# A two-layer recurrent kernel on one core: a new hand-written order of turns on all five engines

## The chip, the cores and the metric

The kernel runs on one core of a Trainium2 chip. The metric is the device time of one execution in microseconds (us). The engines are TensorE (PE in the rows; PEld is its weight load), VectorE (DVE), ScalarE (ACT), GpSimd (POOL) and SyncE (SP), which issues the transfers. All data are float32 unless a row says bf16.

## The reference

The input is x, 8 sequences of 256 tokens with 128 channels. Two layers are computed, each of the same form: x + attention(layernorm(x)) * silu(feed-forward(layernorm(x))).

```python
# layer 0, attention: 8 heads of 16 channels, 64 slots per head
log_f = log_sigmoid(x @ Wf1 @ Wf2); s = 1 - exp(log_f)
hk = hk * exp(g_t)[:, :, None, :] + k_t[..., :, None] * s_t[..., None, :]     # scan over tokens
ok = einsum('bhk,bhkm->bhm', q_t, hk);  qv = softmax(ok)
hv = hv * exp(g_t)[..., :, None] + s_t[..., :, None] * v_t[..., None, :]      # second scan
ov = einsum('bhm,bhmv->bhv', qv_t, hv)
out = rms_norm(ov * sigmoid(gate)) @ Wo
# layer 0, feed-forward: 16 experts, top 8 of them per token, and a shared expert
h = silu(x @ w_gate[e]) * (x @ w_up[e]);  y = sum_e combine[e] * (h @ w_down[e]) + shared
# layer 1, attention: a 4-deep encoder (linear attention with 16 heads, feed-forward of 512), a final layernorm
# layer 1, feed-forward: 2-deep local attention (8 heads of 64, window 64, rotary), feed-forward of 341, residuals
```

## The kernel before

**Layer 0** goes over the 8 sequences, called batches here. Each passes through the stream `slot_attention` (products q, k, v, f; the logarithm of the forget gate, "softplus", on ScalarE, L670 to L684; its running sums, L429 and L435; the products with the masks, L448 and L459; four pairs of scans over two halves of chunk states, L479 on TensorE and L919 on VectorE; then the slots' softmax, L924 on; the second read with the near and far parts, L550 to L579; the gate and the rms norm, L817 on GpSimd and L982 on VectorE) and `read_out` (L586, L593 and the residual). The stream `moe` works on pairs of batches: routing (L622, L1016 to L1035), and 17 experts, each with two products into 256 columns (L606, L607), a tanh on ScalarE (L737), two operations on VectorE (L1011, L1013), the down products (L615), a scaled copy on ScalarE (L746) and an addition on GpSimd (L832).

**Layer 1** has a prologue, two interleaved encoders `a` and `b` over pairs of batches (L1243 transposes the normalised tokens, L1257 to L1314 are the products), the local attention in two streams (`s` for scores, `x` for the mix and its feed-forward, L1332 to L1449), and an end `z`.

**What sets the order.** Each engine runs one string of letters in the table `TURNS`; every letter calls the generator of one stream on that engine and runs it to its next yield. All waits on data are semaphores inside the streams, so the table alone decides what stands before what on an engine:

```python
def turns(order, **streams):
    for name in order:
        next(streams[name])
```

The letters are n, g, r, m (layer 0: norm, slot attention, read-out, moe), and i, a, b, s, x, z among others (layer 1: setup, the two encoders, scores, mix, end).

**The loads.** SyncE first issues the loads of layer 0, the experts' weights last. In its second `g` turn it issues the 16 chunk copies of the second batch (`kv_chunks<-kv`, which need the copy L880 of that batch on VectorE), and right behind them `early.load_weights`: the tables of layer 1 with lnf_s and lnf_b (semaphore `tables_loaded`), then e_col, e_row, e_w (`enc_loaded`), then l_col, l_row, l_w (`loc_loaded`). GpSimd takes them in three turns `i`:

```python
pool.wait_ge(tables_loaded, N_TABLES)          # turn 1: L1599, L1600
yield
pool.wait_ge(enc_loaded, N_ENC * (lf + 1))     # turn 2: L1604, L1605
yield
pool.wait_ge(loc_loaded, N_LOC * (lf + 1))     # turn 3: L1612
```

Of the kernel before, what the change touches and what calls it, by code (L numbers as in the profile page):

```python
# [1054 lines left out]
def layer1(ctx, nc, x1, out, wa, wf, const, psum, early, over):  # L1055
# [626 lines left out]
    def on_vector(dve):  # L1682
# [341 lines left out]
```

## Time and profile before

| | us |
|---|---|
| three runs | 1243.51, 1248.18, 1248.64 (median 1248.18) |
| profiled execution | 1252.46 |
| its span | 1250.7 |
| busy: PE, DVE, ACT, POOL | 1080.8 (86%), 961.2 (77%), 691.5 (55%), 588.0 (47%) |
| mean granted TensorE clock | 0.945 of full |

The profiled execution took 4.3 us more than the median of the three runs; 1.8 us of it lie outside the span. Layer 0 fills the first half: the last batch's attention ends near 580 us, and layer 1's streams begin among it from about 500 us. In a row of the timeline the columns are: start, length, engine, line, operation, tiles written and read, shape, number of instructions merged, and in brackets the idle time ahead of it with what ended it.

### The profile page before, as it was taken

The page shows a single profiled execution, that of the slowest core. Times are in us where ns is not written, and L with a number is a line of the kernel's source. Part 1 is how long each engine was busy: PE and PEld are TensorE (multiplying, and loading weights), DVE is VectorE, ACT ScalarE, POOL GpSimd, SP SyncE. Part 2 cuts the span into 40 slices and gives each one's busy share as a digit, 9 for nine tenths or more (in the row PEclk, how much of TensorE's full clock was granted, in tenths as well). Part 3 has the DMA queues.
Part 4 walks back from the last instruction along what each step waited for, and adds up shares of the span by engine and source line. Part 5 has one row for each costly group of instructions (what it writes and reads, how often), then busy time and mean ns, then how long its engine had stood idle before and what let it go on. Part 6 is the DMA issues. An engine that isn't in the chain of part 4 may idle for free.

```text
span 1250.7 us, 26796 instructions
## 1 busy us (share of the span) xinstructions
PE 1080.8 (86%) x10016; PEld 791.8 (63%) x10032; DVE 961.2 (77%) x2142; ACT 691.5 (55%) x1724; POOL 588.0 (47%) x542
## 2 busy tenths in 40 slices
PE   4994898989998999687889779878988989998986
PEld 3772776777776867466656556465655665765664
DVE  2764788788888878888976876777687899788885
ACT  3560456574746465456476546645656556655452
POOL 3221232333233332665855466456665667365542
PEclk8996999999999999789999889888999999998999
DMA  5012000000000000102200000000000000000001
GB/s 173 2 31 79 10 7 23 2 23 3 14 2 23 2 14 2 49 9 77 101 10 6 9 11 12 8 4 12 10 11 3 12 12 9 3 10 12 18 21 34
DMA packets 25566, 27.25 MB, mean 22 GB/s; under 512 B 8496, under 2 KB 20288, under 8 KB 25440
## 3 DMA queue, kind: packets, MB, share of 16 engines
q1 hardware_dynamic: 25008, 24.77, 7.0%
q8 instruction: 81, 1.33, 0.5%
q10 hardware_dynamic: 432, 0.79, 0.2%
q14 instruction: 45, 0.37, 0.1%
HBM read 16.11 MB, written 2.10 MB: 15 GB/s over the span
## 4 chain that ended last, share of the span: by engine, by line
PE 24%; DVE 16%; POOL 4%; issue 4%; ACT 3%; DMA 3%; SPq 0%; DVEq 0%; ACTq 0%
PE bank L1314 3%; PE bank L1342 3%; PE bank L1306 3%; PE bank L1441 2%; DMA l_s<-l_x 2%; POOL l_turned L1640 2%; PE bank L1449 2%; DVE e_n L1173 2%; DVE sim_max L1812 1%; DVE sim L1818 1%; POOL rnorm L1644 1%; DVE l_sq L1787 1%; DVE norm L1783 1%; PE bank L1243 1%; PE bank L1406 1%
## 5 line engine op out<-in xcount | busy, mean ns | idle before, releaser
L832 POOL TENSOR_TENSOR y<-y,part 128x256 f32<-128x256 f32 x128 | 96.7, 756 | 236.9 <-ACT part L746 234.9
L746 ACT ACTIVATE part<-bank,mix 128x128 f32<-128x128 f32 x272 | 85.3, 372 | 91.7 <-PE bank L615 85.7
L1640 POOL TENSOR_TENSOR l_turned<-l_qk,l_rot 128x256 f32<-128x256 f32 x128 | 124.4, 1003 | 24.6 <-ACT l_qk L1508 24.6
L1648 POOL TENSOR_TENSOR sim<-sim,sim_rec 128x1024 f32<-128x1024 f32 x32 | 61.7, 1928 | 126.4 <-DVE sim_rec L1824 126.4
L1644 POOL TENSOR_TENSOR rnorm<-norm,half_pow 128x16 f32<-128x16 f32 x32 | 103.3, 3227 | 4.8 <-DVE norm L1784 3.9
L1342 PE MATMUL bank<-l_w,l_h 128*128 128x512 f32 x192 | 95.7, 623 | 0.9 <-ACT l_h L1502 0.6
L615 PE MATMUL bank<-w_down_t,hid 128*128 128x128 f32 x544 | 90.5, 292 | 5.6 <-DVE hid L1013 4.6
L737 ACT ACTIVATE tanh_g<-bank 128x256 f32<-128x256 f32 x136 | 53.0, 390 | 73.8 <-PE bank L607 56.0
L615 PEld LDWEIGHTS bank<-w_down_t,hid 128*128 128x128 f32 x544 | 76.9, 196 | 24.0 <-issue 15.2
L606 PE MATMUL bank<-xn_t,w_in_t 128*128 128x256 f32 x272 | 88.2, 407 | 1.4 <-ACT part L746 1.4
L1530 ACT ACTIVATE sim<-sim 128x128 f32<-128x128 f32 x256 | 75.3, 296 | 22.3 <-DVE sim L1818 22.1
L607 PE MATMUL bank<-xn_t,w_in_t 128*128 128x256 f32 x272 | 83.6, 390 | 0.0
L1011 DVE SCALAR_TENSOR_TENSOR hid<-tanh_g,bank 128x256 f32<-128x256 f32 x136 | 55.6, 409 | 26.8 <-ACT tanh_g L737 26.2
L1623 POOL TENSOR_TENSOR e_rstd<-e_var,half_pow 128x4 f32<-128x4 f32 x32 | 36.6, 1143 | 73.0 <-DVE e_var L1169 73.0
L1783 DVE TENSOR_REDUCE norm<-l_sq 128x16 f32<-128x1024 f32 x32 | 38.9, 1217 | 36.3 <-ACT l_sq L1512 36.2
L1352 PE MATMUL bank<-layer_tables,l_qk 128*128 128x128 f32 x256 | 38.4, 298 | 31.9 <-DVE l_qk L1795 31.7
L1306 PE MATMUL bank<-e_h,e_w 128*128 128x512 f32 x128 | 63.9, 618 | 0.9 <-ACT e_h L1487 0.9
L1524 ACT ACTIVATE l_q_t<-bank 128x512 f32<-128x512 f32 x32 | 19.1, 596 | 77.3 <-PE bank L1352 77.3
L1173 DVE TENSOR_SCALAR e_n<-x_enc,e_mom,e_rstd 128x128 f32<-128x128 f32 x128 | 56.2, 499 | 6.8 <-POOL e_rstd L1623 6.8
L1013 DVE TENSOR_TENSOR hid<-hid,bank 128x256 f32<-128x256 f32 x136 | 57.2, 421 | 4.7
L607 PEld LDWEIGHTS bank<-xn_t,w_in_t 128*128 128x128 f32 x272 | 53.6, 197 | 7.9
L1352 PEld LDWEIGHTS bank<-layer_tables,l_qk 128*128 128x128 f32 x256 | 31.4, 152 | 40.4 <-DVE l_qk L1795 38.1
(261 smaller groups left out, 2992.9 us busy)
## 6 DMA issues: line engine op xcount, KB each, us to landing
l_v<-l_v SPq DMA_DIRECT2D x32, 128.0 KB, 2.3
e_w<-L_attn_w SPq DMA_DIRECT2D x4, 768.0 KB, 6.9
w_in_t<-L_ffn_w_in SPq DMA_DIRECT2D x4, 512.0 KB, 5.8
kv_chunks<-kv SPq DMA_DIRECT2D x128, 16.0 KB
l_wm<-L_ffn_w SPq DMA_DIRECT2D x2, 789.0 KB, 7.6
l_w<-L_ffn_w SPq DMA_DIRECT2D x2, 768.0 KB, 9.3
w_down_t<-L_ffn_w_down SPq DMA_DIRECT2D x4, 256.0 KB, 6.3
e_row<-L_attn_row SPq DMA_DIRECT2D x2, 512.0 KB, 5.4
```

Of the source, the lines that this page charges most:

```text
L606: pe.matmul(M.tile(job)[:, 0:T], w_in_t[:, e, 0, :], h, start=True, stop=True)
L607: M.is_filled(pe.matmul(M.tile(job)[:, T:2 * T], w_in_t[:, e, 1, :], h, start=True, stop=True), job)
L615: last = pe.matmul(M.tile(job)[:, t * D:(t + 1) * D], hid[:, n % 2, t * P:(t + 1) * P], w_down_t[:, e, :], start=True, stop=True)
L746: last = act.activation(part[:, n % 2, t, :], M.tile(job)[:, t * D:(t + 1) * D], ACT.Copy, scale=mix[:, p, t, e:e + 1])
L832: ins = pool.tensor_tensor(y[:, p], y[:, p], part[:, n % 2], ALU.add)
L1173: last = dve.tensor_scalar(dst[:, t, :], x[:, t, :], mom[:, t, 0:1], rstd[:, t:t + 1], ALU.subtract, ALU.mult)
L1306: bank.is_filled(pe.matmul(bank.tile(job)[:], w1[:, k * P:(k + 1) * P], e["h"][:], start=True, stop=True), job)
L1342: Lo.is_filled(pe.matmul(Lo.tile(job)[:], l_h[:, t * P:(t + 1) * P], l_w[lf][:, a * INNER:(a + 1) * INNER], start=True, stop=True), job)
L1352: last = pe.transpose(Lo.tile(job)[:, j * P:(j + 1) * P], src, ident[:])
L1530: last = act.activation(sim[:, t, h, :], sim[:, t, h, :], ACT.Exp, accum_out=sim_sum[:, t, h:h + 1])
L1640: last = pool.tensor_tensor(turned[:, t, hs, to], qk[:, t, hs, src], by, ALU.mult)
L1644: pool.tensor_tensor(rnorm[:, t, :], norm2[:, t, :], half_pow[:], ALU.pow).then_inc(SL["rnorm"], 1)
```

## The change

The five strings of `TURNS` are written anew. No instruction is added, taken away or changed, no tile is moved and no wait is altered inside a stream. SyncE's string differs in one exchange of two neighbouring turns near its end. The others differ at the start (up to the second pair's routing, L622, which is about the 170th turn of TensorE), then are the same but for exchanges of neighbours up to about the 549th turn of TensorE, and differ in many places from there to the end. The first line of TensorE's string:

```diff
     "tensor": (
-        "ggggmmggmmmgggmmgmgmmgmgmgmmgmgmmmmggmmmmggmmmggmggggggmmmmgggrgggrmmggrmmrmgggmmgrgrgggggggggmmggggggggmmmmgg"
+        "ggggggggggmmgmgggmmggmmggmmggmmggggggggmmmmgggrgggrmmggrmmmrgggmmgmgrmmgmmgmgmmgmgmmmrggmmmgmgggggggggmmmmgggr"
```

**The start of layer 0, TensorE.** L417 and L422 are the products for the forget gate, L429 and L435 its running sums, L622 the routing, L606, L607 and L615 the experts. Before:

```order
L622 MATMUL bank<-gate_t,xn_t 128x16 x2
L606 MATMUL bank<-xn_t,w_in_t 128x256
L607 MATMUL bank<-xn_t,w_in_t 128x256
L417 MATMUL bank<-w_f,fg 128x512 x2
L422 MATMUL bank<-w_f,fg 128x128 x2
L606 MATMUL bank<-xn_t,w_in_t 128x256
L607 MATMUL bank<-xn_t,w_in_t 128x256
L615 MATMUL bank<-w_down_t,hid 128x128 x2
L606 MATMUL bank<-xn_t,w_in_t 128x256
L607 MATMUL bank<-xn_t,w_in_t 128x256
L429 MATMUL bank<-softplus,tables 128x512 x2
L435 MATMUL bank<-tables,softplus 128x32 x8
```

The same place now:

```order
L417 MATMUL bank<-w_f,fg 128x512 x2
L422 MATMUL bank<-w_f,fg 128x128 x2
L429 MATMUL bank<-softplus,tables 128x512 x2
L435 MATMUL bank<-tables,softplus 128x32 x8
L448 MATMUL bank<-q_heads,qk_t 64x256 x8
L622 MATMUL bank<-gate_t,xn_t 128x16 x2
L606 MATMUL bank<-xn_t,w_in_t 128x256
L607 MATMUL bank<-xn_t,w_in_t 128x256
L459 MATMUL bank<-qk_t,tables 64x256 x8
```

The forget gate's whole chain and the first masked product moved ahead of the routing and of the first experts. Behind them, between two pairs of scans, one expert stands now where two stood.

**Behind the first batch's second read, GpSimd.** L1599 and L1600 are the first setup turn, L1604 and L1605 the second, L817 is the rms of the first batch's output. Before:

```order
L811 COPY v_keep<-kv 128x256
L1599 CAST ident_b<-layer_tables 128x128
L1600 CAST window_b<-layer_tables 128x256
L1604 TENSOR_SCALAR e_row<-e_row 128x2x128
L1605 TENSOR_SCALAR bq<-e_col 128x2
L832 TENSOR_TENSOR y<-y,part 128x256
L817 TENSOR_TENSOR og_rms<-og_ms,half_pow 128x16
```

The same place now:

```order
L1599 CAST ident_b<-layer_tables 128x128
L1600 CAST window_b<-layer_tables 128x256
L832 TENSOR_TENSOR y<-y,part 128x256
L817 TENSOR_TENSOR og_rms<-og_ms,half_pow 128x16
L832 TENSOR_TENSOR y<-y,part 128x256
L1604 TENSOR_SCALAR e_row<-e_row 128x2x128
L1605 TENSOR_SCALAR bq<-e_col 128x2
L832 TENSOR_TENSOR y<-y,part 128x256 x8
```

The second setup turn moved behind the rms; the first stands where it stood. The additions L832 ahead of this place fell from 13 in a row to 5, and 8 follow it: seven experts of the first pair of batches moved from before it to behind it. On VectorE the same seven experts stand now behind the use of the rms (L982), among the second batch's masks and scans (L896 to L919), where only that pair's routing stood.

**Layer 1's first mix, TensorE.** L1449 is the last product of a mix, L1296 the output product of an encoder, L1243 a transpose of an encoder, L1306 the product behind it. Before, from the last masked product of the mix on:

```order
L1441 MATMUL bank<-l_s,l_wm 85x512
L1243 MATMUL bank<-layer_tables,e_n 128x128 x4
L1449 MATMUL bank<-l_wm,sim_t 128x128 x12
L1342 MATMUL bank<-l_w,l_h 128x512 x4
L1390 MATMUL bank<-layer_tables,sim 128x128 x8
L1342 MATMUL bank<-l_w,l_h 128x512 x2
L1406 MATMUL bank<-sim_t,l_v 64x128 x8
```

The same place now:

```order
L1441 MATMUL bank<-l_s,l_wm 85x512
L1296 MATMUL bank<-e_w,e_at 128x128 x4
L1449 MATMUL bank<-l_wm,sim_t 128x128 x12
L1342 MATMUL bank<-l_w,l_h 128x512 x4
L1390 MATMUL bank<-layer_tables,sim 128x128 x8
L1342 MATMUL bank<-l_w,l_h 128x512 x2
L1406 MATMUL bank<-sim_t,l_v 64x128 x8
```

Encoder b's second transpose (L1243) went out of this place to 20 turns later, and its output product (L1296), which stood 10 rows earlier, came into it. Many such moves by 1 to 20 turns, in both directions, make up the rest of the difference in layer 1.

## Rows read from the trace of the kernel before

**Rows 1.** Busy time per engine, granted clock, DMA share, GB/s, in 60-us stretches.

```profile
60.00:120.00 60.00, 42.39 (x544) 30.78 (x548) 33.23 (x81) 23.84 (x50) 13.47 (x17) 0.81 0.17 58
...
300.00:360.00 60.00, 57.03 (x723) 45.30 (x724) 49.64 (x108) 36.23 (x87) 19.93 (x24) 1.00 0.04 9
```

**Rows 2.** Timeline of PE at the start.

```profile
13.81 1.72 PE L409 MATMUL bank<-w_kv,xn_t 128*128 128x256 f32 x4
19.72 1.01 PE L622 MATMUL bank<-gate_t,xn_t 128*128 128x16 f32 x4 [4.19 <-issue]
...
22.55 1.22 PE L417 MATMUL bank<-w_f,fg 16*128 16x512 f32 x2
...
30.89 1.98 PE L429 MATMUL bank<-softplus,tables 128*128 128x512 f32 x4 [1.80 <-ACT softplus L684]
...
44.40 0.70 PE L606 MATMUL bank<-xn_t,w_in_t 128*128 128x256 f32 x2
44.94 0.59 PE L607 MATMUL bank<-xn_t,w_in_t 128*128 128x256 f32 x2
45.37 0.61 PE L615 MATMUL bank<-w_down_t,hid 128*128 128x128 f32 x4
```

**Rows 3.** Timeline of ACT, the last operation of the forget gate's chain.

```profile
29.78 1.06 ACT L684 ACTIVATE softplus<-softplus 128x1024 f32<-128x1024 f32 x1
```

**Rows 4.** Timeline of DVE: first and last scan pair, slots, last copy of the second batch.

```profile
44.63 1.23 DVE L919 TENSOR_TENSOR_SCAN k_state<-bank,chunk_decay 128x512 f32<-128x512 f32 x1 [0.67 <-PE bank L479]
...
56.99 1.22 DVE L919 TENSOR_TENSOR_SCAN k_state<-bank,chunk_decay 128x512 f32<-128x512 f32 x1 [0.22 <-PE bank L479]
...
64.15 0.69 DVE L924 TENSOR_TENSOR slots<-bank,from_mid 128x512 f32<-128x512 f32 x1 [2.14 <-remote]
...
78.24 0.42 DVE L880 COPY kv<-bank 128x256 f32<-128x256 f32 x1
```

**Rows 5.** Timeline of SP: issues of transfers.

```profile
16.84 73.44 SPq L354 DMA_DIRECT2D kv_chunks<-kv  x32
90.32 0.44 SPq L228 DMA_DIRECT2D layer_tables<-tables  x1
```

**Rows 6.** Timeline of POOL, 95 to 103 us.

```profile
95.97 0.30 POOL L1599 CAST ident_b<-layer_tables 128x128 bf16<-128x128 f32 x1 [12.81 <-DMA lnf_b<-L_attn_lnf_b]
96.21 0.40 POOL L1600 CAST window_b<-layer_tables 128x256 bf16<-128x256 f32 x1
100.61 0.86 POOL L1604 TENSOR_SCALAR e_row<-e_row 128x256 f32<-128x256 f32 x1 [4.00 <-DMA e_w<-L_attn_w]
...
101.63 0.72 POOL L832 TENSOR_TENSOR y<-y,part 128x256 f32<-128x256 f32 x1
102.31 2.93 POOL L817 TENSOR_TENSOR og_rms<-og_ms,half_pow 128x16 f32<-128x16 f32 x1
```

**Rows 7.** Timeline of DVE where it resumes; an expert's second operation there.

```profile
105.27 0.94 DVE L982 TENSOR_TENSOR og<-og,og_rms 128x256 f32<-128x256 f32 x1 [16.96 <-POOL og_rms L817]
```

```profile
127.38 0.42 DVE L1013 TENSOR_TENSOR hid<-hid,bank 128x256 f32<-128x256 f32 x1
```

**Rows 8.** Timeline of PE: the second batch's sums, its states, the second pair's routing.

```profile
87.43 3.39 PE L429 MATMUL bank<-softplus,tables 128*128 128x512 f32 x4 [0.69 <-ACT softplus L684]
...
131.18 2.11 PE L492 MATMUL bank<-tables,k_state 128*128 128x128 f32 x16
...
195.38 0.52 PE L622 MATMUL bank<-gate_t,xn_t 128*128 128x16 f32 x4
```

**Rows 9.** Busy time in stretches of 5 us, columns as in rows 1.

```profile
20.00:25.00 5.00, 5.00 (x17) 3.10 (x17) 3.21 (x17) 0.92 (x3) 0.00 (x0) 0.50 0.12 22
...
120.00:125.00 5.00, 2.97 (x48) 1.82 (x40) 3.38 (x5) 0.09 (x1) 0.00 (x0) 0.50 0.00 0
```

**Rows 10.** Timeline in layer 1: encoder b's second norm: its statistics, its transpose.

```profile
628.75 0.87 DVE L1164 BATCH_NORM_STATS2 e_stats<-x_enc 128x6 f32<-128x128 f32 x4
```

```profile
637.22 0.60 PE L1243 MATMUL bank<-layer_tables,e_n 128*128 128x128 f32 x4
```

More of the change, by code:

```diff
@@ new lines @@
+        "mrmsmmmmssmmmmssrsmmmmmmmmsmsrmssmmmmsmmmmxxrraasaxxxbxasxbxassssxbssxxbxaxaxssbsssbxxxsbaxxsxxbxssssxxssxxaxa"
+        "xaxssabaassbsbbbasbbsaaxssxssxssxxabxbxbbssaasssaxaxxsbxxxsxbssssxssxxbaxxbxaxssxaassabsaasbbbsbaxxssxssxssxbb"
+        "xaxssaasssbxbxxsbxxsxxabsssxsssxxabxxxxssxabasssbbsaaasaxxssxssxssxabxaxassbbbbssbsxbxsxaxsxxbxssxssssxxaaxxax"
+        "bxssxbbssasabsaasbxssssxbssxxaxbaxaxassaaasssxbxxsbbxsxxaxsssxsssxxbbxxbxbssaaxssasxbbsabbsaxxsssasbssaxbxxxxs"
+        "sssbsabaasaaasabssssbsbbxsbxbbxssxaxxaaxassbsabxabbxxaxxasbxxsxbassbabaaassasasxxxxxbxbbbbssbbassaasabxbbsabsa"
@@ new lines @@
+        "asabssbsssbbaaaaaaasbsbbbbxbxxbxaxxsasxasxabxxbbbsaxxaxbxxabaxxbxxbxxaxaaaabaabbbbxbxxbxxxxx"),
+    "scalar": (
+        "gggggggggggmmmmmmmmmmmgggggmgggmgmmgggggmmggggmmmgggmmmrmmmmmmmmmmmmmmmggggmgmgggmgmmggggggmgggmmmgggmmmrmmmmm"
+        "mmmmmmmmmmmmmggggmgmmgggmgmmgggggmgmgggmmmgggmmmmmmmmmmmmrmmmmmmmmmmgggmgmmmgmmgggmgmmgggggmgmgggmmmgggmmmmmmm"
+        "mmmmmmmmmmmmmmmgggmgmmmgmmgggmmrgggmgggmgmgggmmmgggmmmmmmmmmmmmrmmmmmmmmmmgggmgmmmgmmgggmgmmgggggmgmgggmmmgggm"
+        "mmmmmmmmmmmmmmmmmmmmmgggmgmmmgmmgggmrgmggmgggmggggmmmgggmmmmmmmmmmmmmmmrmmmmmmmmgggggmgggmmgmgsmsssssmsssssmmm"
+        "ssasmmmsmmmsmsmmmmssmsmmmssssmmmmmmssmmmmssmmmmmmmmrmasxxaxxxbxssbxsssssxsssxxxaxbssssxsxbssasssssxxsssxxaxaxa"
+        "ssabssbbbbasssaxssxsssxsssxxbxabssbssaxsxssssssssssxxbaxxxaxssaassabsbbbssxxbssasssxxsssxxassssbxbsxasssbsssss"
+        "ssxxxxxxssassbsaassxxassasssxxsssxabxssbbbbssxsxssabssssssssxxaxxxbxssassbsassxsssssxbsssxxaxaxaassassxbsxssbb"
+        "sasssssssxxbbzxxxssaxssabsbssxxsbssssasssxxxxssssbaasaaassbsssssbssbbxsbxassassbabxxbaxxsxxssassbsaaaasssssxxx"
+        "xxbxbbbbssassabsabsbsasssssssbsaaaaasbsbbbbxxasaszbxabxsbxxxzxsaxxbxxxxaaaaabbbbbxxz"),
@@ L1915 @@
+        "mggmpmmmmmmmmrmmmmmmmmggmmrmmmmmmmmmmmmmiomssssmamsmsmpmmsmsmsmsmmmmmmrmmmobspsxssssxiixassbssssxasbsssssxxass"
+        "ssssbxassssssbxxssssssxasbsssssxaxbssssssxsasssssxbxassssssbxssssssaxxbsssssasbassssbssaxbxsssassbxsazzzbzzzss"
+        "xabxxzzzzzz"),
     "vector": (
[L1916 to L1917 removed]
@@ L1923 @@
-        "sbbasbbsbsaasabbabsaasbasxbbaxaabsxbasabbsabsbsbxaaxzaxzbbzbzaxaasabzabasasbbxzsbaabbaxbbxbxazzzbxzxxzxz"),
+        "nnnrgggggmmggmggmmggmggmggmggmmgggggmmnrrnggrrmrrrrrmrgggmggmmggmggmmggmggrmrggmmmmmgggggmmrrggrrrrrrrmmgrggmm"
+        "ggmggmggmmggmmggmggmgmggggmrmrmgmgmmrrnnrrrrmmrrgggmrgmggmgmrggmmggmmggmmggmmgmggggmrmrmgmgmmrrpprrrmmgggmrggr"
+        "mggmrmggmmrggmgmgmggmmrmgmggggmrmrmggmmmrrnrrrrmmrrgggmrgmggmgmrggmmggmmggmmggmmgmggggmrmrmgmgmmrrpprrrmmgggmr"
+        "ggrmggmrmggmmrggmgmgmggmmrmgmggggrmrmmggmrrmmrrrrrrrmgggmmggrmggmggmmggmmggmmggmmgggggmomqqassssmrmrmasmmrsmms"
@@ L1924 @@
+        "rspmrmrrmmpsmmsmmsmrrsmmrmrmqmrsrrabaabasspasxpaaqsbssbbxbasxbaxsbbassxxxsbbxbsssxsaaasssbbsabssasxaabbasxaaxs"
+        "bbaassxxbxsbbasxssbbsxbsaassassssbbxsaxbxsaassxaxxsabbbbsxssaabsxababsabssbsbsssxaasxaxsbbssbxxsxsxssaaasxabbb"
+        "absaassabasbbassbbsxsxbxasassaxxsxsxssbsbaabasaxssabasabbbsbssabasbaxsbxbssbxsaasssbabxsabaaxaxaxaabbsbbaasbab"
+        "bssxsbbsbaassabbabsaaxbasabaabbssxababbsabsbsbxaasazzbbxxbxazzxzasaabbbabzsaasbsxbbaaabbxbxxazzzbxzxxzxz"),
 }
```

37 lines of the change are left out of this document (6 added, 31 removed).

## The prediction, made before the kernel was run

> **What bounds the kernel now.** I read the busy shares first, then the busy time in stretches, then the timelines of single engines where a stretch falls off. In the steady part of layer 0 TensorE is the bound: it is busy 57.03 of 60 us at full clock [rows 1]. The stretch from 60 to 120 us is far from that: 42.39 us busy, at 0.81 of the clock. So the first thing to explain is why the first 130 us are poor, and there are two reasons.
>
> The first is the start. TensorE ends L409 at 15.53, idles 4.19 us ahead of the routing L622 for the experts' weights (the profile names no engine that it waits for; the loads were the last issued), and only behind the routing and an expert comes the forget gate's product L417, at 22.55 [rows 2]. From there the chain over ScalarE ends at 30.84 [rows 3], and TensorE, which waited for it, starts the sums L429 at 30.89 [rows 2]. The scans, the slots and the second batch's copy all hang on it [rows 4].
>
> The second is a stall. SyncE issues the second batch's chunk copies and, right behind them at 90.32, the tables of layer 1 [rows 5]; GpSimd waits 12.81 us for them ahead of L1599 and 4.00 us more ahead of L1604, and only then makes the rms of the first batch [rows 6]. VectorE sat 16.96 us for that rms [rows 7]. When work resumes the clock is at half, and TensorE is busy only 2.97 of 5 us, VectorE 3.38 of 5 [rows 9].
>
> **The change, part by part.** All times below are against the profiled execution (1252.46 us, span 1250.7), which lies 4.3 us above the median of the runs shown (1248.18).
>
> *Start.* L417 no longer stands behind the routing and an expert. Its input comes from products ahead of L409, so it can start when L409 ends: 15.5 in place of 22.55, 7.0 us earlier. The chain behind it takes what it took, 30.84 − 22.55 = 8.3 us, so L429 starts at about 23.9, also 7.0 earlier. From L429 to the first scan the trace has 44.63 − 30.89 = 13.7 us, with five experts' products among them; now two experts' first halves stand there. That is worth something (I take 1.7 us of a possible 3 × 1.5), and it is nearly paid back, because TensorE has nothing to do while it waits for the softplus: about 6 us idle ahead of L429. How L429 runs behind such idle time is in the rows: 3.39 us at 87.43, where the stretch is at the lower clock, against 1.98 at 30.89, where TensorE had run experts up to it [rows 2, 8]. So +1.4, and the first scan comes at 44.6 − 7.0 − 0.3 = 37.3.
>
> The Trainium skill's page "TensorE: Matmul & The Clock Gate", section on the clock gate, says that an idle array gets only half of its clock pulses, 1.2 GHz, until it has been busy again. By that rule the new order, which takes the experts out of the softplus' shadow, pays for its idle time in every product up to L459 and not in L429 alone; with the products from L429 to L459 doubled the first scan would come some 3 us later than I say. The trace agrees in L429's two durations; the price for the others no row shows.
>
> The spacing of the four scan pairs was (56.99 − 44.63) / 3 = 4.1 us [rows 4]. Two experts stood in each; VectorE had two scans of 1.2 and four expert operations of 0.42 [rows 4, 7], 4.1 us together, so VectorE set it. With one expert it has 3.3; TensorE's two sets of products and the hand-over between them come to something like as much. I take 3.5, so three spacings give −1.9. The slots L924 come at 64.15 − 7.3 − 1.9 = 55.0, and the copy L880, which ended at 78.66, ends near 69.4: −9.2 in all. Bounds: −7.0 − 3 × 0.8 = −9.4 with VectorE as the limit, plus up to 1.5 if the removed experts were all on the path (−11); and −4 if the clock stays low up to the scans and the spacing is unchanged.
>
> *Stall.* The tables' issue follows the chunk copies, which follow L880. L1599 started 95.97 − 78.66 = 17.3 us after it [rows 4, 6], and nothing of that is changed: the first setup turn still stands ahead of the rms. What goes from its path is the second turn: 4.00 us of waiting, and with L1604 and L1605 the time from 100.61 to 101.63, together 101.63 − 96.61 = 5.0 us. Now: 17.3 + 0.64 (the two casts) + 0.72 (L832) + 2.93 (the rms) = 21.6 us behind L880, where it was 26.6. So L982 comes at 69.4 + 21.6 = 91.0 in place of 105.27, −14.3. VectorE still waits there: its reading of the first batch ended at 105.27 − 16.96 = 88.3, that is 9.7 us behind L880, so a wait of about 12 us stays. The casts' wait, 12.81 us, stays near 13. L1604 waits behind the rms now; nothing of layer 0 is queued behind it but additions into y that are needed much later.
>
> *Debt.* Seven experts of the first pair, which were done in the time gained, now lie behind the stall. One costs TensorE 0.54 + 0.43 + about 0.5 = 1.5 us (from the starts of L606, L607 and L615, with the down product's length [rows 2]) and VectorE 0.84. Seven are 10.5 and 5.9 us. From L982 to L492 the trace has 131.18 − 105.27 = 25.9 us [rows 7, 8], in which TensorE is idle 2.0 of 5 us [rows 9], some 10 us in all, and VectorE 1.6 of 5, some 8 us. So nearly all of the debt fits into idle time, and it also keeps the clock up. Some does not fit, since the scans and experts alternate on VectorE; I take +3, between 0 and 10.5. L492 comes at 131.2 − 14.3 + 3 = about 120.
>
> From the second pair's routing on the orders agree: 195.38 becomes about 184.4, −11. Up to there the other parts are exchanges of neighbours, costed at nothing; what covers them is a TensorE queue that is full. In the steady part nothing hangs on a fixed time, and TensorE has no room to catch up or to lose (57.03 of 60), so −11 is carried to about 537 us.
>
> *Layer 1.* Every engine's order differs there in many places by 1 to 20 turns, both ways, with the same instructions. I cannot sum these; the exchange in the order rows shows the kind. Encoder b's second norm ran from its statistics at 628.75 to its transpose at 637.22, 8.5 us, in the shadow of a mix [rows 10]. Its output product is now later and its transpose 20 turns later. Where a mix covers it, that costs nothing; where it does not, up to 8.5 us. Against it, other turns come earlier. I take 0, with 6 on either side.
>
> The sum is −11: 1252.5 becomes 1241.5, and the median 1248.2 becomes **1237**.
>
> **The rivals.** No change (0.20): the first setup turn still stands ahead of the rms, and with it 12.81 of the 16.96 us; the debt lies in the way in full (+10.5 in place of +3) and eats what was won. Then −11 + 7.5 = −3.5, 1244.7. For it: the scans' waits on each other are not all filled by experts. Against it: TensorE idle 2.0 of 5 us just there.
>
> Slower (0.12): encoder b's chain, put off in layer 1, comes due uncovered. The place is the end of a mix, with L1449 on TensorE and the result on VectorE, where b's transpose now stands behind it. Each full exposure costs 8.5 us. Slower by 0.5% (6.2 us, about what a measurement of this kernel can tell from no change) needs 17.2 us lost, two of the eight passes in full; three give 1237 + 25.5 − 6 (what else came earlier) = 1256. For it: the moves are as long as 20 turns. Against it: b's later products keep their places further on, and another encoder and the scores run beside it.
>
> Better (0.18): the debt is hidden whole (−3), the removed experts were on the path (−2), and layer 1's new order saves 6: 1226. For it: room for the debt is there by the sum; against it: three favourable ends at once.
>
> That the change does nothing is not likely: −7.0 at the start rests on one operation with its inputs ready.
>
> **How the numbers follow.** The forecast has 0.50, with a range of its own from 1230 to 1243 (the debt from 0 to 6, layer 1 ±5). Faster is the forecast and the better case, 0.68; within 0.5% the first rival, 0.20; slower 0.12. The range from 1226 to 1252 leaves out half of the slower case and a little on each side.
>
> **What would show it.** L417 at about 15.5 and L429 near 24; the first scan near 37, L880 ending near 69; L1599 about 17 us behind it, and L817 directly after one addition; L982 near 91 with a wait of about 12 us; L492 near 120; the second routing near 184. TensorE's stretches from 300 us on look as before. If L417 waits for something else, if the tables land later behind L880 than 17.3 us, or if L492 comes at 127, layer 0's part is wrong. If the routing is at 184 and the end is not 11 us earlier, layer 1's is.

## The result: 3% faster, three times what was forecast

| | us |
|---|---|
| before, four runs | 1243.12 to 1248.64, median 1245.85 |
| after, four runs | 1206.74, 1207.22, 1210.27, 1213.44, median 1208.74 |
| ratio after to before | 0.9697, 95% interval 0.966 to 0.9734 |
| profiled execution after, its span | 1206.74, 1204.1 |
| busy after: PE, DVE, ACT, POOL | 1059.1 (88%), 958.6 (80%), 692.9 (58%), 583.8 (48%) |
| mean granted TensorE clock after | 0.968 of full |

The median fell by 37 us, where 11 were forecast, and 1208.7 lies below the range (1226 to 1252). The direction was right. The two profiled executions differ by more than the medians, 46.6 us of span, because that of before (1252.46) lies 6.6 us above its median and that of after 2 below. A profile is one execution, and two profiles of the same order can differ by several microseconds; where that matters, the other profiles are named too.

**Layer 0 in the profile after.** The columns are those of the rows of before.

TensorE's timeline at the start, answering to [rows 2]:

```profile
15.35 1.29 PE L417 MATMUL bank<-w_f,fg 16*128 16x512 f32 x4
...
22.74 3.78 PE L429 MATMUL bank<-softplus,tables 128*128 128x512 f32 x4 [5.35 <-ACT softplus L684]
26.31 3.46 PE L435 MATMUL bank<-tables,softplus 128*128 128x32 f32 x16
29.70 1.99 PE L448 MATMUL bank<-q_heads,qk_t 64*64 64x256 f32 x16
31.62 1.03 PE L622 MATMUL bank<-gate_t,xn_t 128*128 128x16 f32 x4
```

The same sums L435 in the kernel before:

```profile
32.71 1.87 PE L435 MATMUL bank<-tables,softplus 128*128 128x32 f32 x16
```

VectorE's timeline after, answering to [rows 4]:

```profile
40.76 1.23 DVE L919 TENSOR_TENSOR_SCAN k_state<-bank,chunk_decay 128x512 f32<-128x512 f32 x1
...
50.38 1.22 DVE L919 TENSOR_TENSOR_SCAN k_state<-bank,chunk_decay 128x512 f32<-128x512 f32 x1 [0.18 <-PE bank L479]
...
56.65 0.69 DVE L924 TENSOR_TENSOR slots<-bank,from_mid 128x512 f32<-128x512 f32 x1 [2.38 <-remote]
...
70.74 0.42 DVE L880 COPY kv<-bank 128x256 f32<-128x256 f32 x1
```

The forget gate's product starts at 15.35 in place of 22.55, and the sums L429 at 22.74 in place of 30.89, so the chain is 8.1 us earlier. Then four of those are lost: L429 takes 3.78 us in place of 1.98 and L435 3.46 in place of 1.87 [rows 2 show the former], and the first scan comes at 40.76, 3.9 us earlier than before. The busy time by stretches goes with it: the clock is at half (0.50, that is 1.2 GHz) from 20 to 35 us, around and behind the 5.35 us in which TensorE waited for the softplus.

```profile
20.00:25.00 5.00, 2.26 (x3) 1.17 (x4) 0.00 (x0) 4.09 (x5) 0.00 (x0) 0.50 0.12 23
25.00:30.00 5.00, 5.00 (x22) 3.96 (x24) 1.38 (x2) 2.21 (x5) 0.00 (x0) 0.50 0.11 21
30.00:35.00 5.00, 5.00 (x32) 2.88 (x30) 2.70 (x13) 2.41 (x6) 0.00 (x0) 0.50 0.00 0
```

This is one execution. Seven profiles of this study begin with exactly this new order up to the first scan (after and six of the experiments below), and seven with the old one:

| start | profiles | first scan at, us | mean |
|---|---|---|---|
| old | 7 | 44.3 to 50.4 | 47.2 |
| new | 7 | 36.8 to 41.8 | 39.1 |
| new, L435 in 3.46 and L448 in 1.99 us | 3 (after is one) | 40.8, 41.1, 41.8 | |
| new, L435 in 1.87 and L448 in 1.09 us | 4 | 36.8, 37.7, 37.8, 37.9 | |

So the same new order reached the first scan up to 5 us apart, by how many products took their low-clock durations. One of the four early ones, the kernel with the new first part only:

```profile
23.99 3.67 PE L429 MATMUL bank<-softplus,tables 128*128 128x512 f32 x4 [5.79 <-ACT softplus L684]
27.50 1.87 PE L435 MATMUL bank<-tables,softplus 128*128 128x32 f32 x16
```

Only L429 pays there. The clock column of that profile reads 1.00 even at this L429, whose 3.67 us are near the 3.78 of the row at half clock and far from the 1.98 of [rows 2], so here the durations are what to go by. What decides between the two courses no run here shows.

GpSimd's timeline at the tables, answering to [rows 6]:

```profile
88.39 0.30 POOL L1599 CAST ident_b<-layer_tables 128x128 bf16<-128x128 f32 x1 [12.73 <-DMA lnf_b<-L_attn_lnf_b]
88.63 0.40 POOL L1600 CAST window_b<-layer_tables 128x256 bf16<-128x256 f32 x1
88.99 0.72 POOL L832 TENSOR_TENSOR y<-y,part 128x256 f32<-128x256 f32 x1
89.67 2.93 POOL L817 TENSOR_TENSOR og_rms<-og_ms,half_pow 128x16 f32<-128x16 f32 x1
92.57 0.72 POOL L832 TENSOR_TENSOR y<-y,part 128x256 f32<-128x256 f32 x1
93.49 1.42 POOL L1604 TENSOR_SCALAR e_row<-e_row 128x256 f32<-128x256 f32 x1 [0.19 <-DMA e_w<-L_attn_w]
```

VectorE's use of the rms, and TensorE's states and second pair's routing, answering to [rows 7, 8]:

```profile
92.64 0.94 DVE L982 TENSOR_TENSOR og<-og,og_rms 128x256 f32<-128x256 f32 x1 [9.64 <-POOL og_rms L817]
```

```profile
118.92 2.16 PE L492 MATMUL bank<-tables,k_state 128*128 128x128 f32 x16 [1.81 <-DVE k_state L919]
...
184.31 0.52 PE L622 MATMUL bank<-gate_t,xn_t 128*128 128x16 f32 x4
```

The tables land 88.39 − 71.16 = 17.2 us behind L880's end (17.3 before), the rms follows after one addition, and the second setup turn is no longer in its way: L1604, now behind the rms, waits 0.19 us. The routing comes at 184.31 in place of 195.38: 11.1 us, where 11 were forecast. That the two agree so closely is in part luck of the two executions: the five profiles with the old order of layer 0 have this routing at 195.4 to 200.0 (mean 198.0), the six with the new one at 181.3 to 186.1 (mean 183.0), 15 us apart. The runs of the first experiment below, which time whole executions, put layer 0 at 8.7 us (5.2 to 12.2).

**Layer 1.** The remaining 26 us lie behind that routing. The mix's result on VectorE (L1859, eight of them) is a mark that both kernels have. From the first to the last it took 603.0 us in the profile of before and 574.6 in that of after. Busy time and clock of exactly these stretches, before and then after:

```profile
641.30:1244.30 603.00, 527.45 (x3749) 367.96 (x3747) 464.77 (x1056) 346.54 (x872) 345.03 (x273) 0.95 0.05 11
```

```profile
623.20:1197.80 574.60, 510.92 (x3752) 357.44 (x3750) 464.57 (x1061) 347.86 (x873) 342.31 (x275) 0.99 0.05 12
```

TensorE's idle time fell from 75.6 to 63.7 us, and its busy time, for the same work, from 527.5 to 510.9, with the clock up from 0.95 to 0.99. VectorE's busy time didn't change. By this pair of profiles 16.5 of the 28.4 us are products that ran at a higher clock and 11.9 are idle time that went; how much of the clock's part belongs to the order is told in the last section. TensorE's waits in the two stretches (columns: what waited, for what, us in total, times, longest), before:

```profile
PE bank L1352 <- DVE l_qk L1795: 18.0, 9, 4.4
PE bank L1243 <- DVE e_n L1173: 7.4, 7, 1.7
PE bank L1332 <- DVE sim L1818: 6.1, 6, 2.0
PE bank L1449 <- DVE sim_t L1854: 5.5, 5, 1.7
```

and after:

```profile
PE bank L1352 <- DVE l_qk L1795: 7.7, 5, 3.9
PE bank L1285 <- DVE e_kv_mat L1746: 7.4, 6, 2.0
PE bank L1406 <- ACT sim_t L1545: 7.1, 10, 0.9
PE bank L1243 <- DVE e_n L1173: 5.6, 7, 1.9
```

The waits for the rotated keys (L1795) lost 10.3 us, and those at L1332 (a bank that VectorE frees, 6.1 us) and at L1449 (5.5 us) left the head of the list. Others grew: L1285 had 3.6 us in before and L1406 had 4.6. No single one accounts for the stretch.

### The profile page after: what moved, and what is told of

It reads as the page before. It is cut to its first block, busy times and chain, and to the rows that moved or that the text cites. A ratio compares the mean times of both kernels' runs of the same rounds, so it can differ in the third digit from the quotient of the medians.

```text
span 1204.1 us, 26796 instructions
## 1 busy us (share of the span) xinstructions
PE 1059.1 (88%) x10016; PEld 777.0 (65%) x10032; DVE 958.6 (80%) x2142; ACT 692.9 (58%) x1724; POOL 583.8 (48%) x542
## 4 chain that ended last, share of the span: by engine, by line
PE 49%; DVE 26%; ACT 10%; issue 8%; POOL 3%; another core or an unknown queue 1%; DMA 1%; POOLq 0%; SPq 0%; DVEq 0%; ACTq 0%
PE bank L615 4%; PE bank L1342 4%; PE bank L1314 4%; PE bank L606 4%; PE bank L607 3%; PE bank L1306 3%; PE bank L479 3%; ACT sim L1530 3%; PE bank L565 2%; PE bank L1449 2%; DVE l_sq L1787 2%; DVE norm L1783 1%; DVE l_sq L1793 1%; PE bank L459 1%
## 5 line engine op out<-in xcount | busy, mean ns | idle before, releaser
L832 POOL TENSOR_TENSOR y<-y,part 128x256 f32<-128x256 f32 x128 | 97.5, 762 | 231.2 <-ACT part L746 229.2
L1640 POOL TENSOR_TENSOR l_turned<-l_qk,l_rot 128x256 f32<-128x256 f32 x128 | 117.0, 945 | 14.1 <-ACT l_qk L1508 14.1
L1644 POOL TENSOR_TENSOR rnorm<-norm,half_pow 128x16 f32<-128x16 f32 x32 | 105.9, 3308 | 2.6 <-DVE norm L1784 1.2
L1342 PE MATMUL bank<-l_w,l_h 128*128 128x512 f32 x192 | 93.0, 612 | 5.4 <-ACT l_h L1502 4.2
L615 PE MATMUL bank<-w_down_t,hid 128*128 128x128 f32 x544 | 89.8, 290 | 6.4 <-DVE hid L1013 5.5
L615 PEld LDWEIGHTS bank<-w_down_t,hid 128*128 128x128 f32 x544 | 76.7, 195 | 25.5 <-issue 15.7
L737 ACT ACTIVATE tanh_g<-bank 128x256 f32<-128x256 f32 x136 | 53.0, 389 | 65.4 <-PE bank L607 55.3
L606 PE MATMUL bank<-xn_t,w_in_t 128*128 128x256 f32 x272 | 86.8, 401 | 0.2 <-issue 0.2
L607 PE MATMUL bank<-xn_t,w_in_t 128*128 128x256 f32 x272 | 82.2, 384 | 0.0
L1623 POOL TENSOR_TENSOR e_rstd<-e_var,half_pow 128x4 f32<-128x4 f32 x32 | 39.1, 1222 | 78.1 <-DVE e_var L1169 77.9
L1306 PE MATMUL bank<-e_h,e_w 128*128 128x512 f32 x128 | 63.1, 607 | 2.8 <-ACT e_h L1487 2.4
L1173 DVE TENSOR_SCALAR e_n<-x_enc,e_mom,e_rstd 128x128 f32<-128x128 f32 x128 | 61.7, 542 | 3.9 <-POOL e_rstd L1623 3.8
L1342 PEld LDWEIGHTS bank<-l_w,l_h 128*128 128x128 f32 x192 | 32.7, 192 | 39.8 <-issue 17.8
L607 PEld LDWEIGHTS bank<-xn_t,w_in_t 128*128 128x128 f32 x272 | 52.8, 194 | 7.5
L1441 PE MATMUL bank<-l_s,l_wm 128*128 128x512 f32 (+1 forms) x96 | 48.5, 618 | 5.3 <-ACT l_o L1562 3.9
```

The lines of the kernel that those rows point to most:

```text
L606: pe.matmul(M.tile(job)[:, 0:T], w_in_t[:, e, 0, :], h, start=True, stop=True)
L607: M.is_filled(pe.matmul(M.tile(job)[:, T:2 * T], w_in_t[:, e, 1, :], h, start=True, stop=True), job)
L615: last = pe.matmul(M.tile(job)[:, t * D:(t + 1) * D], hid[:, n % 2, t * P:(t + 1) * P], w_down_t[:, e, :], start=True, stop=True)
L832: ins = pool.tensor_tensor(y[:, p], y[:, p], part[:, n % 2], ALU.add)
L1173: last = dve.tensor_scalar(dst[:, t, :], x[:, t, :], mom[:, t, 0:1], rstd[:, t:t + 1], ALU.subtract, ALU.mult)
L1306: bank.is_filled(pe.matmul(bank.tile(job)[:], w1[:, k * P:(k + 1) * P], e["h"][:], start=True, stop=True), job)
```

## The experiments

The theory after the result: layer 0 gives its 11 us by the start and the stall, as forecast; layer 1 gives the other 26 us by itself, because its order leaves fewer waits between the engines on the path, spread over its passes. The rivals: layer 1 is faster because of the earlier start; the later placing of the second set of tables holds it; or a few misplaced turns hold it.

In the first six experiments the order of turns is cut and joined: each engine runs one kernel's string up to a place, and from there the other's, less the turns already taken. The computation is whole in every kernel here.

**Cut in layer 0: the first part alone.**

```diff
 # each of the five strings; "new" and "old" are after's and before's
-old
+new up to a cut in the steady part of layer 0 (TensorE's 400th turn), then old
```

> The new order up to a cut in the steady part of layer 0 (near 350 us), the old order from there on. Theory: the two halves are independent and the first is worth what the two traces differ by at the second pair's routing, 11.1 us: 1235 beside 1246 for the kernel before. Rival: the gain of layer 0 is what makes layer 1 faster (it starts at another time, with other work beside it), so this kernel has most of the 37 us and comes to 1215 to 1225.

Measured: 1237.15 beside 1246.74, ratio 0.993 (0.9902 to 0.9958), which is 8.7 us. The rival, that the early start makes layer 1 faster, is out.

**The second part alone.**

```diff
-old
+old up to the same cut, then new
```

> The old order up to the same cut in layer 0, the new order from there on. Theory: 26 us faster than before, 1220, with the stall of 17 us ahead of the first batch's rms still in its trace and the second routing at 195. Rival: layer 1's new order pays only together with the earlier start, so this kernel gains under 15 us (1231 or more).

Measured: 1218.56, ratio 0.977 (0.9734 to 0.9807), 28.7 us. The two parts sum to 37.4, and both together gave 37.8 (0.0303 of 1246.7). Within the noise they are independent, and layer 1 is worth about three times layer 0.

**Up to the end of the transition.**

```diff
-old
+new up to TensorE's 677th turn (the third scores), then old
```

> The new order up to the end of the transition into layer 1 (its first four scores' products, near 660 us), the old order from there on. Theory: the transition is a small part; in the trace after the result of the first mix comes 18.1 us earlier, 11 of it from layer 0, so 7 more: 1246 - 18 = 1228. Rival: the later placing of the second set of tables and the transition hold most of layer 1's gain, and the rest follows by itself: 1215 or less.

Measured: 1231.29, ratio 0.9866 (0.9839 to 0.9893), 16.7 us: 8.0 more than the first part alone (5.9 by the medians), where the theory had 7.

**Up to the third encoder pass.**

```diff
-old
+new up to TensorE's 775th turn (third pass of encoder a), then old
```

> The new order up to the third encoder pass (near 740 us), the old order from there on. Theory: layer 1's gain is spread over its passes: in the traces the mixes' results are 18 us earlier until the third and 27, 36 and 46 us earlier at the fourth, sixth and last, so this kernel is not faster than the one cut at the transition by more than 4 us: 1224 to 1228. Rival: the gain comes from the first passes' order, and the later difference only follows: 1215 or less.

Measured: 1223.25, ratio 0.9815 (0.9786 to 0.9845). That is 23.1 us, 6.4 more than up to the transition by the ratios and 8.0 by the medians. The theory had at most 4 more (1224 to 1228), so it missed, if by little: the two intervals just touch. The profiled spans of the two are alike, 1225.7 and 1225.8, but the first is of that kernel's slowest execution of four (1227.75) and the second of the other kernel's fastest of four (1227.92), so they say nothing against the medians. The rival (1215 or less) is out: 14.5 us by the medians are still to come behind this cut.

**From the third encoder pass on.**

```diff
-old
+old up to the cut of the experiment before, then new
```

> The old order up to the third encoder pass (the cut near 740 us), the new order from there on. Theory: the gain of the late part is its own: from the spans' marks the passes behind the cut are worth 15 us, so 1231 beside 1246. Rival: the late part needs what the new order prepared before the cut (encoders that stand 14 us further ahead of the mixes at the third pass), and gains under 5 us by itself: 1241 or more.

Measured: 1235.64, ratio 0.9908 (0.9877 to 0.994), 11.5 us. Between the theory's 15 and the rival's 5; the marks tell why, below.

**Up to the fifth encoder pass.**

```diff
-old
+new up to TensorE's 1018th turn (fifth pass), then old
```

> The new order up to the fifth encoder pass (near 1000 us), the old order from there on. Theory: the gain grows evenly over the passes; the mix result of that place is about 10 us ahead of the old order's from the third pass on, and the kernel ends 26 to 30 us before the kernel before: 1216 to 1220. Rival: the last passes hold it, and this kernel is within 3 us of the one cut at the third pass (1223).

Measured: 1213.07, ratio 0.9727 (0.9699 to 0.9756), 34.0 us, more than the 26 to 30 expected; the rival (1223) is out. By the medians 4 us are left for the last passes; its profile has 584.5 us from the first to the last mix result, 10 more than that of after.

The marks of these kernels' profiles, in us: from the eighth routing (L622) to the first mix's result (L1859), from there to the third result, and to the eighth and last.

| kernel | routing to 1st | 1st to 3rd | 3rd to 8th |
|---|---|---|---|
| before | 135.6 | 161.8 | 441.2 |
| new first part only | 134.7 | 158.5 | 438.2 |
| after | 128.1 | 161.6 | 413.0 |
| new second part only | 127.9 | 161.6 | 417.2 |
| new up to the third pass | 128.1 | 153.6 | 440.2 |
| old up to the third pass | 135.0 | 169.5 | 415.4 |

The transition gives 7 us. The first passes of the new order (161.6) are not faster than the old: 3 us slower than the 158.5, and level with the 161.8 in the profile of before, which come with a lower clock (last section). The later passes are 21 to 28 us faster. The kernel that is new only up to the third pass is 5 us faster than the old order in the stretch with the joint (153.6), and the one that joins there the other way is 8 to 11 us slower (169.5). In the kernel after, the encoders' third result (L1774 on VectorE) starts at 725.3, 21.5 us behind the second mix's at 703.8; in the kernel with the new first part only they are 740.4 and 704.8, 35.6 us apart. So the new order runs the encoders further ahead of the scores. That it pays for this lead once, and that the lead is what fills the later waits, is how I read these numbers; it is argued and not shown, since the lead was not varied by itself.

**The second setup turns back.**

```diff
 # GpSimd, against after; additions and turns between left out
 L1594 TENSOR_TENSOR g_rstd<-g_var,half_pow 128x4
+L1604 TENSOR_SCALAR e_row<-e_row 128x2x128
+L1605 TENSOR_SCALAR bq<-e_col 128x2
...
+L1612 TENSOR_TENSOR l_rot<-layer_tables,l_row 128x512
 L1640 TENSOR_TENSOR l_turned<-l_qk,l_rot 128x8x32 x4
...
-L1604 TENSOR_SCALAR e_row<-e_row 128x2x128
-L1605 TENSOR_SCALAR bq<-e_col 128x2
-L1612 TENSOR_TENSOR l_rot<-layer_tables,l_row 128x512
```

> The kernel after, with the setup turns of the second set of tables (L1604 and L1612 at 601 us) moved back ahead of the third scores' products, as in the kernel before. Theory: they delay GpSimd's turning (L1640) by the wait for the transfers and by 3 us of work, worth 2 to 5 us: 1211 to 1214 beside 1209. Rival: these turns are covered by the scores' softmax: within 2 us of the kernel after.

Measured: 1209.73, ratio to before 0.9688 (0.9647 to 0.9728), the kernel after had 0.9697. By the runs there is no difference. In the profile the two turns wait for transfers again,

```profile
576.37 0.88 POOL L1604 TENSOR_SCALAR e_row<-e_row 128x256 f32<-128x256 f32 x1 [2.33 <-DMA e_w<-L_attn_w]
...
582.04 1.30 POOL L1612 TENSOR_TENSOR l_rot<-layer_tables,l_row 128x512 f32<-128x512 f32 x1 [1.29 <-DMA l_w<-L_ffn_w]
```

and the transition takes 131.3 us in place of 128.1 and 126.5 (the latter in the kernel with both first setup turns late, which has the same transition). Some 3 us are possible, hidden by the runs' scatter. The rival that the second set's placing holds layer 1's gain is out.

**One kind of turn moved: the tokens' transpose.**

```diff
 # TensorE, against before, at 13 places of layer 1; one of them
-L1332 MATMUL bank<-layer_tables,x_loc 128x128 x2
 L1441 MATMUL bank<-l_s,l_wm 128x512 x2
+L1332 MATMUL bank<-layer_tables,x_loc 128x128 x2
```

> The kernel before, with one kind of turn moved in layer 1 on TensorE alone: each transpose of the tokens for the next scores (L1332, from the fourth scores on) two turns later. TensorE waited at it for VectorE to free the bank (L1818), 5.4 us behind the first mix in the run of the first part and 0.9 with the new order. Theory of single misplaced turns: this wait is one of the pieces of layer 1's gain and can be had by itself, 3 to 5 us less: 1242 beside 1247. Rival: the order as a whole sets how far the encoders are ahead of the scores, TensorE waits for the same results a turn later, and the change is within 1.5 us.

Measured: 1250.66 beside 1250.73, ratio 1.0003 (0.9973 to 1.0033). The rival held. The wait that was aimed at, 6.1 us in before, is gone. In its place the wait at L1243 for e_attn is 6.3 us, where it was 3.8, the one at L1275 for e_kv is 5.0, where it was 2.9, and some smaller ones grew. From the first to the last mix result it is 603.0 us again, with 75.5 us of TensorE idle as in before, its longest waits being:

```profile
PE bank L1352 <- DVE l_qk L1795: 17.5, 9, 4.4
PE bank L1243 <- DVE e_n L1173: 6.5, 7, 1.7
PE bank L1243 <- DVE e_attn L1756: 6.3, 2, 4.7
PE bank L1449 <- DVE sim_t L1854: 5.5, 5, 1.7
```

**One kind of turn moved: the mix's output product.**

```diff
 # TensorE, against before, at four places
-L1424 MATMUL bank<-l_wm,l_o 128x128 x8
 L1352 MATMUL bank<-layer_tables,l_qk 128x128 x8
+L1424 MATMUL bank<-l_wm,l_o 128x128 x8
```

> The kernel before, with one other kind of turn moved on TensorE alone: the output product of the mix (L1424, 1.95 us) from ahead of the scores' first pair of transposes to between the two pairs (L1352), at four places, where TensorE waited 4.38 and 4.14 us for VectorE's rotated keys (L1795). Theory of single misplaced turns: at the two places with a wait 1.9 us of it are filled, 3 to 4 us less: 1243 beside 1247. Rival: within 1.5 us, because the mix's result comes later by as much and the wait reappears behind it.

Measured: 1255.24, ratio 1.0037 (1.0009 to 1.0065): slower by 4.6 us (1 to 8), which neither side had expected. The waits for l_qk are 20.8 us in place of 18.0, a wait at L1433 of 4.4 us is 6.3, and from the first to the last mix result it is 606.0 us in place of 603.0. I read this as the later product delaying what another engine had queued behind it; which operation that is was not traced.

**Only the second setup turn behind the rms.**

```diff
 # GpSimd, against before
+L832 TENSOR_TENSOR y<-y,part 128x256
+L817 TENSOR_TENSOR og_rms<-og_ms,half_pow 128x16
+L832 TENSOR_TENSOR y<-y,part 128x256
 L1604 TENSOR_SCALAR e_row<-e_row 128x2x128
 L1605 TENSOR_SCALAR bq<-e_col 128x2
-L832 TENSOR_TENSOR y<-y,part 128x256
-L817 TENSOR_TENSOR og_rms<-og_ms,half_pow 128x16
-L832 TENSOR_TENSOR y<-y,part 128x256
```

> The kernel before, with only GpSimd's second setup turn (L1604, L1605) moved behind the first batch's rms and one addition. Theory: the 4.0 us wait and 1.0 us of work leave the rms' path: L982 5 us earlier, and 5 us at the end: 1241 beside 1246. Rival: what is behind the stall runs at half clock and waits on its own chain, so that less than 2 us arrive at the end.

Measured: 1241.33 beside 1249.57, ratio 0.9951 (0.9929 to 0.9973), 6.1 us (3.4 to 8.9). The theory's 5 us is inside, and the rival's 2 is not.

**Both first setup turns behind the rms, nothing else of the change.**

```diff
 # GpSimd, against before
+L832 TENSOR_TENSOR y<-y,part 128x256
+L817 TENSOR_TENSOR og_rms<-og_ms,half_pow 128x16
+L832 TENSOR_TENSOR y<-y,part 128x256
+L829 COPY y<-part 128x256
 L1599 CAST ident_b<-layer_tables 128x128
 L1600 CAST window_b<-layer_tables 128x256
 L1604 TENSOR_SCALAR e_row<-e_row 128x2x128
 L1605 TENSOR_SCALAR bq<-e_col 128x2
-L832 TENSOR_TENSOR y<-y,part 128x256
-L817 TENSOR_TENSOR og_rms<-og_ms,half_pow 128x16
-L832 TENSOR_TENSOR y<-y,part 128x256
-L829 COPY y<-part 128x256
```

> The kernel before, with only GpSimd's first two setup turns moved behind the first batch's rms and two additions; nothing else of the change. Theory: the rms waits for its own input alone, L982 comes 14 us earlier (of the 16.96 us wait 3 stay), and 10 to 13 us of it reach the end, as much as the whole new order of layer 0 gives: 1233 to 1236. Rival: the second batch's chain behind it is bounded by TensorE, which has experts and masks left to do, and half is lost: 1239 to 1241.

Measured: 1234.73 beside 1246.94, ratio 0.9899 (0.9866 to 0.9932), 12.6 us, as expected. VectorE's wait is down to 3.04 us, and the second pair's routing stands at 182.28, as early as in the profiles of the whole new order of layer 0 (181.3 to 186.1):

```profile
92.91 0.94 DVE L982 TENSOR_TENSOR og<-og,og_rms 128x256 f32<-128x256 f32 x1 [3.04 <-POOL og_rms L817]
```

So a move of two turns on one engine is worth as much as the whole new order of layer 0, and perhaps more: 12.6 us (8 to 17) against 8.7 (5 to 12).

**The same move on the kernel after.**

```diff
 # GpSimd, against after
+L832 TENSOR_TENSOR y<-y,part 128x256
+L817 TENSOR_TENSOR og_rms<-og_ms,half_pow 128x16
+L832 TENSOR_TENSOR y<-y,part 128x256 x9
 L1599 CAST ident_b<-layer_tables 128x128
 L1600 CAST window_b<-layer_tables 128x256
-L832 TENSOR_TENSOR y<-y,part 128x256
-L817 TENSOR_TENSOR og_rms<-og_ms,half_pow 128x16
-L832 TENSOR_TENSOR y<-y,part 128x256
 L1604 TENSOR_SCALAR e_row<-e_row 128x2x128
 L1605 TENSOR_SCALAR bq<-e_col 128x2
-L832 TENSOR_TENSOR y<-y,part 128x256 x8
```

> The kernel after, with both of GpSimd's first setup turns (L1599, L1600 and L1604, L1605) moved from around the first batch's rms to behind the first pair's last expert. Theory: the rms no longer waits for the tables, L982 comes about 10 us earlier behind L880 (12.7 us of waiting gone, but the reading and the rms take about 12.6), and 6 to 9 us of it reach the end: 1200 to 1203 beside 1209 for the kernel after. Rival: TensorE is so full of the seven experts there that the earlier rms only fills what they filled: within 2 us of the kernel after.

Measured: 1200.63, ratio to before 0.9615 (0.958 to 0.965), against 0.9697 for the kernel after: about 10 us by the ratios and 8 by the medians. L982 waits 2.19 us in place of 9.64:

```profile
85.53 0.94 DVE L982 TENSOR_TENSOR og<-og,og_rms 128x256 f32<-128x256 f32 x1 [2.19 <-POOL og_rms L817]
```

**And the routing with the first expert's products in the softplus' gap.**

```diff
 # TensorE, against the kernel just above
 L422 MATMUL bank<-w_f,fg 128x128 x2
+L622 MATMUL bank<-gate_t,xn_t 128x16 x2
+L606 MATMUL bank<-xn_t,w_in_t 128x256
+L607 MATMUL bank<-xn_t,w_in_t 128x256
 L429 MATMUL bank<-softplus,tables 128x512 x2
 L435 MATMUL bank<-tables,softplus 128x32 x8
 L448 MATMUL bank<-q_heads,qk_t 64x256 x8
-L622 MATMUL bank<-gate_t,xn_t 128x16 x2
-L606 MATMUL bank<-xn_t,w_in_t 128x256
-L607 MATMUL bank<-xn_t,w_in_t 128x256
```

> The kernel with both setup turns late, and TensorE's routing and first expert product moved from behind the masked product L448 to ahead of the sums L429, into TensorE's 5 us wait for the softplus. Theory: the products L429 to L448 ran at half clock because TensorE had been idle (L429 3.78, L435 3.46, L448 1.99 us in the kernel after, against 1.98, 1.87 and 1.09 at full clock); work in the gap brings the clock back sooner and the first scan from 40.8 to about 38, 2 to 3 us at the end. Rival: the experts' weights land at 19.7, only 3 us of work fit, the clock stays low until the same time and the first scan moves by less than 1 us.

Measured: 1197.06, ratio to before 0.9599 (0.9568 to 0.9629). Its interval overlaps that of the kernel above, so the 3.6 us between the medians are not shown by the runs. TensorE in the profile:

```profile
19.88 1.01 PE L622 MATMUL bank<-gate_t,xn_t 128*128 128x16 f32 x4 [2.73 <-issue]
...
22.57 3.01 PE L429 MATMUL bank<-softplus,tables 128*128 128x512 f32 x4
25.43 1.87 PE L435 MATMUL bank<-tables,softplus 128*128 128x32 f32 x16
27.22 1.09 PE L448 MATMUL bank<-q_heads,qk_t 64*64 64x256 f32 x16
```

VectorE's first scan and the clock of two stretches:

```profile
35.78 1.23 DVE L919 TENSOR_TENSOR_SCAN k_state<-bank,chunk_decay 128x512 f32<-128x512 f32 x1
```

```profile
20.00:25.00 5.00, 5.00 (x12) 3.06 (x13) 0.00 (x0) 4.09 (x5) 0.00 (x0) 0.53 0.12 23
25.00:30.00 5.00, 3.92 (x46) 2.94 (x48) 2.99 (x8) 4.09 (x10) 0.00 (x0) 1.00 0.10 20
```

The clock is back at 25 us in place of 35, L435 takes 1.87 us in place of 3.46, and the first scan comes at 35.78, where it was 41.09 in the kernel above and 40.76 in the kernel after. Those 5 us are not the move's, as far as is shown: in four other profiles of the unchanged start L435 took 1.87 us as well and the first scan came at 36.8 to 37.9. Against these the move is worth 1 to 2 us, and that filling the gap brings the clock back sooner is not shown. This is the kernel with the lowest median of the study, 4% below before and about 12 us below after.

Not tried: the new order of layer 1 on one engine alone. The engines' orders there lean on one another, and one engine's string doesn't go with the other four's.

## Why the prediction was wrong

**The start.** L417 at 15.5 was 15.35; L429 at 23.9 was 22.74, since from L417 to L429 it is now 7.4 us, and was 8.3. The first scan was forecast at 37.3. In the profile of after it came at 40.8, 3.5 us late: I priced the low clock on L429 alone, +1.4, and this execution has +1.8 there, +1.6 on L435 and +0.9 on L448. The Trainium skill's page "TensorE: Matmul & The Clock Gate", section on the clock gate, says that an idle array runs at 1.2 GHz until it has been busy again; the estimate made from it, with the low clock up to L459 and the scan some 3 us later, fits this execution and two others (40.8 to 41.8). The sum fits the remaining four of the same order (36.8 to 37.9), in which L429 alone is long. So the term was not wrong, but it was a single number where the order has two courses. The means of the seven old and seven new starts differ by 8.1 us, where 7.3 were forecast. The scans' spacing, forecast 3.5, was (50.38 − 40.76) / 3 = 3.2; it took 0.9 us back. L880's end, forecast 69.4, was 71.2 in after, that is −7.5 us and not −9.2.

**The stall.** The distances were right. The tables landed 17.2 us behind L880 (17.3), L982 came 92.64 − 71.16 = 21.5 us behind it (21.6), and VectorE waited 9.64 us, where I had said about 12; two expert operations ahead of it, 0.84 us, and a later reading are the difference. That the second setup turn is worth 5 us was borne out on the old order (6.1 us, 3.4 to 8.9).

**The debt.** Smaller than the 3 us taken: L492 came 12.26 us earlier and L982 12.63, so the seven experts cost 0.4 us in this pair, and 1.8 by the means of the six new and five old profiles. Besides filling idle time, they probably kept the clock up: in the six new profiles TensorE is at full clock from about 105 us to 130, where the old ones stand between 0.50 and 0.88. The stretch of after that answers to the second of [rows 9], with more of TensorE and of VectorE busy too:

```profile
120.00:125.00 5.00, 4.72 (x115) 4.38 (x117) 4.21 (x16) 2.04 (x5) 0.00 (x0) 1.00 0.06 16
```

In the pair of profiles this made up for the late scan, so the second routing's −11.1 against my −11 is partly two errors that cancel.

**The step that failed: layer 1.** I took 0 with 6 on either side, for a term that I said I could not sum. It was 26 us by the difference of medians less layer 0's 11, and 28.7 us by the experiment with the second part alone (0.9807 to 0.9734, that is 24 to 33). By the marks, against the kernel with the new first part only, 6.6 us of it are the transition (134.7 to 128.1) and 22.1 the passes behind it (596.7 to 574.6; four other profiles with the new order there have 575.1 to 579.9, which makes it 17 to 22). The bound of 6 was not worked out from anything; the only price that I had beside it was one exposed chain's, 8.5 us. The rows had the size of what could be won in them. In the stretch of layer 1 TensorE was idle 75.6 of 603 us, and it ran at 0.95 of its clock, against 3 of 60 idle and full clock in the steady part of layer 0 [rows 1]. A bound from those rows, all of the idle time and 5% of the 527 us busy, would have been about 100 us on the side of a gain; 28 of it is under a third. I had read no such stretch of layer 1 into the sum, and a range of 6 us either way had nothing under it.

**The rivals.** The first (the debt in full, 1244.7) and the slower one (an encoder's chain uncovered at the end of a mix) did not decide anything. The debt was 0.4 us in the profiles compared. Of the second there is a trace: TensorE's waits at L1285 for e_kv_mat rose from 3.6 to 7.4 us, but those at L1243 for e_n fell from 7.4 to 5.6, and the sum of all idle time fell by 11.9. What I named as the better case, 1226, had the right sign in layer 1 and, with 6 us, less than a quarter of its size.

## What to carry to other kernels

Where a new order touches a region that cannot be summed turn by turn, bound its term by that region's own idle time and clock loss on the busiest engine, both rows of a profile, and not by the price of one exposed chain. A wait of an in-order queue for a transfer that nothing near it needs is the cheapest thing to mend: find the wait, look for the first user of what it waits for, and place it there; here two turns on one engine gave 10 to 13 us. Before a term is called right or wrong by a few microseconds, look at the same place in every profile that shares the order up to there. A wait that is removed by moving one turn on one engine may only move with it, as in one of these experiments, and in another such a move cost time; judge such a move by a mark behind it and not by the wait.

## What was not expected of the hardware

The same instructions in the same order ran at different speed in different executions, by their clock. In the profile of before the second and third stretch between mix results took 82.7 and 82.0 us with TensorE's clock at 0.90 and 0.92; in the kernel with the old order behind the cut in layer 0 they took 79.4 and 79.5, at 0.96 in both:

```profile
720.40:803.10 82.70, 70.51 (x491) 47.17 (x491) 58.44 (x124) 47.83 (x126) 49.58 (x39) 0.90 0.04 9
803.10:885.10 82.00, 68.84 (x487) 46.90 (x486) 57.48 (x128) 46.74 (x124) 48.97 (x37) 0.92 0.04 9
```

```profile
704.80:784.20 79.40, 66.42 (x491) 45.39 (x491) 58.05 (x124) 47.83 (x126) 50.59 (x39) 0.96 0.04 9
784.20:863.70 79.50, 65.88 (x487) 45.31 (x486) 57.48 (x128) 46.52 (x124) 48.98 (x37) 0.96 0.04 9
```

These two stretches are 5.8 us apart. Four profiles whose layer 1 has the old order throughout took 596.7, 596.7, 603.0 and 603.9 us from the first to the last mix result, so the profile of before is one of the slow ones there, while its first scan was one of the early ones of the old start (44.6 in 44.3 to 50.4).

Closing gaps pays twice, as far as these profiles go. In the same four TensorE was idle 74.6 to 77.4 us of that stretch and busy 519.3 to 529.3; in five with the new order (after among them) it was idle 63.5 to 65.4 and busy 510.9 to 516.0. The ranges don't meet in either. So about 12 us of layer 1's gain are idle time (9 to 14 in any pair), and the busy time, for the same products, gave 3 to 18 us more, 10 by the means. That the higher clock follows from the closed gaps is the likely reading; it was not tested by itself.
